# Mixture-of-experts, gate and projections as three float32r products in place of one float32 product

**Profile.** How to read it: one execution, slowest core, us unless ns; L and a number is a source line. 1 busy time by engine, 2 the same in 40 slices (tenths; PEclk the granted TensorE clock), 3 DMA queues, 4 the chain that set the end, 5 groups by cost and what they waited for, 6 DMA issues and landing times.

```text
span 2909.5 us, 61832 instructions
## 1 busy us (share of the span) xinstructions
PE 2659.7 (91%) x27180; PEld 1104.8 (38%) x27180; DVE 813.2 (28%) x1722; ACT 2061.6 (71%) x1553; POOL 177.1 (6%) x86
## 2 busy tenths in 40 slices
PE   6999787878786999999999999999999999999977
PEld 3555433333333333333333333333333333333336
DVE  4555667576765000100010001000100010001047
ACT  2333102020203999999999999999999999999950
POOL 2101003030303000000000000000000000000011
PEclk9999888888887999999999999999999999999999
DMA  3000103030305310210011102001111000000222
GB/s 118 29 29 29 43 8 123 7 123 7 109 7 107 71 19 18 45 37 18 11 24 23 33 18 45 15 11 20 29 38 33 18 16 15 11 11 17 96 78 72
DMA packets 101213, 115.03 MB, mean 40 GB/s; under 512 B 12553, under 2 KB 79379, under 8 KB 100883
## 3 DMA queue, kind: packets, MB, share of 16 engines
q1 hardware_dynamic: 99653, 110.21, 14.8%
q10 hardware_dynamic: 1302, 1.05, 0.1%
HBM read 68.78 MB, written 42.43 MB: 38 GB/s over the span
## 4 chain that ended last, share of the span: by engine, by line
PE 36%; issue 27%; ACT 26%; DVE 11%; SPq 0%; DMA 0%; DVEq 0%; POOL 0%; ACTq 0%; POOLq 0%
ACT room L1036 24%; PE ps L800 9%; PE ps L807 7%; PE ps L587 7%; PE ps L731 7%; PE ps L660 2%; PE ps L568 2%; DVE room L1345 1%; PE ps L700 1%; ACT room L914 1%; PE ps L893 1%; DVE room L1144 1%; DVE room L1398 1%; DVE room L1188 1%; DVE ln_stats L1123 1%
## 5 line engine op out<-in xcount | busy, mean ns | idle before, releaser
L1036 ACT ACTIVATE room<-ps 128x1536 f32<-128x1536 f32 (+1 forms) x1280 | 1849.5, 1541 | 27.8 <-PE ps L800 27.8
L800 PE MATMUL ps<-room 99*32 99x512 bf16 x16384 | 1107.1, 380 | 54.9 <-DMA room<-shq 20.5
L807 PE MATMUL ps<-room 128*32 128x512 f32 x8192 | 1060.5, 593 | 9.5 <-DVE room L1398 8.4
L800 PEld LDWEIGHTS ps<-room 99*32 99x32 bf16 x16384 | 402.9, 95 | 1010.5 <-ACT room L1036 617.7
L1398 DVE COPY room<-ps 128x512 f32<-128x512 f32 x32 | 22.1, 692 | 1712.4 <-PE ps L807 1712.4
L914 ACT ACTIVATE room<-ps 128x1024 f32<-128x1024 f32 (+2 forms) x81 | 74.3, 933 | 562.2 <-PE ps L568 534.3
L587 PE MATMUL ps<-room 128*128 128x512 f32 x640 | 305.2, 634 | 49.5 <-DVE room L1281 27.8
L807 PEld LDWEIGHTS ps<-room 128*32 128x32 f32 x8192 | 245.4, 110 | 229.7 <-DVE room L1398 21.2
L731 PE MATMUL ps<-room 128*128 128x512 f32 x512 | 227.3, 601 | 8.4 <-DVE room L1330 8.4
L587 PEld LDWEIGHTS ps<-room 128*128 128x128 f32 x640 | 128.1, 205 | 211.0 <-issue 177.9
L568 PE MATMUL ps<-ident,room 128*128 128x128 f32 (+2 forms) x650 | 101.4, 308 | 91.0 <-DVE room L1144 49.6
(11 more groups left out here) (126 smaller groups left out, 1033.5 us busy)
## 6 DMA issues: line engine op xcount, KB each, us to landing
room<-q_parts SPq DMA_DIRECT2D x192, 64.0 KB
room<-k_parts SPq DMA_DIRECT2D x24, 384.0 KB
room<-in_L_attn_x SPq DMA_DIRECT2D x16, 512.0 KB, 3.9
v_scratch<-room SPq DMA_DIRECT2D x8, 1024.0 KB, 4.9
room<-v_scratch SPq DMA_DIRECT2D x8, 1024.0 KB, 9.4
attn_scratch<-room SPq DMA_DIRECT2D x256, 32.0 KB, 1.9
room<-attn_scratch SPq DMA_DIRECT2D x16, 512.0 KB, 7.6
k_parts<-room SPq DMA_DIRECT2D x48, 128.0 KB, 3.2
```

The lines of the kernel that those rows point to most:

```text
L800: mm = pe.matmul(ps[VW * c:VW * (c + 1), bank_of(n) + i, :], k_sb[par][0:QKROWS, h, keys], q_sb[j][0:QKROWS, h, :], start=True, stop=True)
L807: mm = pe.matmul(ps[VW * h:VW * (h + 1), ACC, :], v_sb[par][:, t, h * VW:(h + 1) * VW], prob[:, place(t * GH + h), :], start=(t == 0), sto ...
L1036: act.activation(prob[:, ring:ring + SIZES[n], :], ps[:, bank:bank + SIZES[n], :], ACT.Exp, scale=DK ** -0.5).then_inc(exp_s, 1)
```

**Timings so far.**

| what | value |
|---|---|
| time, median of 3 | 2911.58 us |
| profiled execution: time / span | 2911.35 / 2909.5 us |
| busy: TensorE / VectorE / ScalarE / GpSimd | 2659.7 / 813.2 / 2061.6 / 177.1 us |
| one pass of the second stage (640 to 780 us): TensorE / VectorE busy of 140 us | 117.78 / 92.72 us |
| granted clock in that stretch | 0.89 |
| expert products (L731), 487 to 1040 us | 169.4 us busy, 7.5 us idle before them |
| projections and retrieval (L587), same stretch | 89.5 us busy, 32.8 us idle before them |
| values (L757), same stretch | 21.7 us busy |
| gate (L700), same stretch | 21.5 us busy, 5.1 us idle before them |

**Computes.**

```python
x = x + _L0_attn_ref(_layernorm(x), ...)      # test-time memory: gradients, one update, retrieval
# _L0_ffn_ref, on _layernorm(x)
gate_logits = softmax(x @ gate_w + gate_b)     # 8 experts
selected = (gate_logits >= 0.1)
weights = gate_logits * selected
weights = weights / sum(weights)               # 1 where the sum is 0
for e in range(8):
    out = out + weights[:, e:e+1] * (x @ expert_w[e] + expert_b[e])
# _L1_attn_ref, on _layernorm(x), 16 heads of 16
q = x @ Wq + bq;  k = x @ Wk + bk;  v = x @ Wv + bv   # rotary on q and k, softmax attention, @ Wo
x = x + _L1_ffn_ref(_layernorm(x))             # x @ sign(weight).T
```

**Change tried.** Each float32 operand is split into a high part, rounded to float32r by a copy, and a low part, the difference, also float32r. A product becomes three: high x high, high x low (weights), low x high. The activation's high part is the copy out of PSUM (ScalarE, as before) and the low part a new VectorE subtraction. The weights are split by GpSimd: the gate ahead of the first stage, the experts in eight pieces between GpSimd's work of that stage (its loop is unrolled), the projections at the start of the second stage. The gate is computed by token at once; its copy and its turning are gone. The expert banks are used in another order (n + 2). `c_zs` shares the buffer of `c_s`.

```diff
+                def by_token(dst, j, s, high, low):
+                    cols = slice(s * P, (s + 1) * P)
+                    for k in range(KH):
+                        pe.matmul(dst, xh[j][:, k, cols], high(k), start=(k == 0), stop=False)
+                        pe.matmul(dst, xh[j][:, k, cols], low(k), start=False, stop=False)
+                    for k in range(KH):
+                        i = pe.matmul(dst, xl[j][:, k, cols], high(k), start=False, stop=(k == KH - 1))
+                    return i
+
                 def gate(j):
-                    pe.wait_ge(C["xnT"], it * 4 + (j + 1))
-                    for k in range(KH):
-                        i = pe.matmul(ps[0:E, j, :], gate_w[:, k, :], c_xnT[j][:, k, :], start=(k == 0), stop=(k == KH - 1))
-                    i.then_inc(C["gateT"], 1)
-                def gate_by_token(j):
+                    pe.wait_ge(C["xlow"], it * 4 + (j + 1))
                     for s in range(ST):
-                        i = turn(ps[:, 2 + j, s * E:(s + 1) * E], lgT[j][:, s * P:(s + 1) * P], k=E)
+                        i = by_token(ps[:, j, s * E:(s + 1) * E], j, s, lambda k: gwh[:, k, :], lambda k: gwl[:, k, :])
                     i.then_inc(C["gate"], 1)
...
-                        if j == 0 and n == 1:
-                            gate_by_token(1)
+                        if j == 0 and n == 2:
+                            gate(1)
...
-                        for k in range(KH):
-                            if j == 0 and n == 0 and k == KH - 1:
-                                done("lgT", 1)
-                            i = pe.matmul(ps[:, n % 4, :], c_xnT[j][:, k, s * P:(s + 1) * P],
-                                          ew[:, k, 2 * p:2 * p + 2, :].rearrange("p e n -> p (e n)"), start=(k == 0), stop=(k == KH - 1))
-                        i.then_inc(C["moe_mm"], 1)
+                        by_token(ps[:, (n + 2) % 4, :], j, s, lambda k: ewh[:, k, 2 * p:2 * p + 2, :].rearrange("p e n -> p (e n)"),
+                                 lambda k: ewl[:, k, 2 * p:2 * p + 2, :].rearrange("p e n -> p (e n)")).then_inc(C["moe_mm"], 1)
...
                 def project(n, j, i):
-                    feature_major(n, w1p["kq"[i]], c_xnT[j]).then_inc(C["rope_mm"], 1)
+                    pe.wait_ge(w1p_s, 1 + 12)
+                    w = "kq"[i]
+                    for m in range(KH):
+                        cols, dst = slice(m * P, (m + 1) * P), ps[:, 2 * n + m, :]
+                        for k in range(KH):
+                            pe.matmul(dst, w1h[w][:, k, cols], xh[j][:, k, :], start=(k == 0), stop=False)
+                            pe.matmul(dst, w1l[w][:, k, cols], xh[j][:, k, :], start=False, stop=False)
+                        if m == 0:
+                            pe.wait_ge(C["xlow"], it * 4 + (j + 3))
+                        for k in range(KH):
+                            mm = pe.matmul(dst, w1h[w][:, k, cols], xl[j][:, k, :], start=False, stop=(k == KH - 1))
+                    mm.then_inc(C["rope_mm"], 1)
...
# ScalarE
-                    copy(c_xnT[j], pair(2 + j)).then_inc(C["xnT"], 1)
-                    ready("gateT", j)
-                    copy(lgT[j], ps[0:E, j, :]).then_inc(C["lgT"], 1)
+                    copy(xh[j][:], pair(2 + j)).then_inc(C["xnT"], 1)
...
# GpSimd
+            def split(w, high, low, tmp, n):
+                pool.tensor_copy(tmp, w).then_inc(split_s, 1)
+                pool.wait_ge(split_s, 2 * n + 1)
+                pool.tensor_tensor(low, w, tmp.bitcast(F32), ALU.subtract).then_inc(split_s, 1)
+                pool.wait_ge(split_s, 2 * n + 2)
+                pool.tensor_copy(high, w).then_inc(w1p_s, 1)
...
-            with pool.Fori(0, NC // 2) as it:
+            for it in range(NC // 2):
                 for n, s in ((1, s1), (2, s2)):
                     for j in range(2):
                         pool.wait_ge(B[f"u{n}"], it * 2 + (j + 1))
                         pool.tensor_tensor(s[j], s[j], zs[j], ALU.subtract).then_inc(B[f"d{n}"], 1)
+                    split_experts(2 * it + n - 1)
...
# VectorE
+                def low_part(n, j, bank_pair):
+                    def run():
+                        dve.wait_ge(C["xnT"], it * 4 + n + 1)
+                        dve.tensor_tensor(xl[j][:], pair(bank_pair), xh[j][:].bitcast(F32), ALU.subtract).then_inc(C["xlow"], 1)
+                    return run
...
-                    layer_norm(C["ln"], it * 4 + j, j, [c_x[j]], [c_xn[j]], C["xn"])
+                    layer_norm(C["ln"], it * 4 + j, j, [c_x[j]], [c_xn[j]], C["xn"], between=low_part(0, 0, 2) if j == 1 else None)
+                low_part(1, 1, 3)()
...
-                    layer_norm(C["ln"], it * 4 + (2 + j), j, [c_x[j]], [c_xn[j]], C["xn"])
+                    layer_norm(C["ln"], it * 4 + (2 + j), j, [c_x[j]], [c_xn[j]], C["xn"], between=low_part(2, 0, 3) if j == 1 else None)
...
+                    if j == 0 and i == 1:
+                        low_part(3, 1, 3)()
```

More of the change, by code:

```diff
@@ L24 @@
 BF16 = mybir.dt.bfloat16
+F32R = mybir.dt.float32r
 I32 = mybir.dt.int32
@@ L114, in build @@
         PH = 49240
+        at_room = (nc.sbuf_base + 31) // 32 * 32
         room = sb("room", [P, PH])
@@ L130, in take, with rounded @@
             return a
+        def rounded(name, shape, at=None):
+            if at is None:
+                at = used[0]
+                used[0] += int(np.prod(shape))
+                assert used[0] <= PH, used[0]
+            return nc.alloc_sbuf_tensor_at(name, [P, *shape], F32R, offset=at_room + 4 * at)
         def two(shape, dt=F32, parts=P):
@@ L136, in build @@
         used[0] = PH - (3 * KH * D + 2 * D)
-        w1p = {n: take([KH, D]) for n in ("q", "k")}
-        w1 = {"v": take([KH, D])}
+        at_w1 = {}
+        w1p, w1 = {}, {}
+        for n in ("q", "k", "v"):
+            at_w1[n] = used[0]
+            (w1 if n == "v" else w1p)[n] = take([KH, D])
+        w1h = {n: rounded(f"w1_high_{n}", [KH, D], at_w1[n]) for n in at_w1}
         eb = take([D], parts=E)
@@ L142, in build @@
         ew = take([KH, E, D])
+        ewh = rounded("experts_high", [KH, E, D], 0)
         w0 = {n: take([KH, D]) for n in ("k", "q", "v", "1", "2")}
@@ L146, in build @@
         assert used[0] <= GH * T // 2, "keys are loaded here when the last experts are done"
+        gate_w = take([KH, E])
+        gwh, gwl = rounded("gate_high", [KH, E]), rounded("gate_low", [KH, E])
+        at_lr = used[0]
         wlrb = take([KH, P])
-        gate_w = take([KH, E])
         brow = take([D], parts=len(BIAS))
+        w1l = {"v": rounded("w1_low_v", [KH, D], at_lr)}
         GC = 4
@@ L160, in build @@
         gcol = two([4, 1])
+        EC = CH
+        split_tmp = take([EC]).bitcast(F32R)
+        at_ewl = at_w1["q"] - KH * E * D
+        ewl = rounded("experts_low", [KH, E, D], at_ewl)
+        assert used[0] <= at_ewl
         wffn, wlt = (a.rearrange("p k t -> p (k t)")[:, 0:KH * D].rearrange("p (k n) -> p k n", k=KH) for a in zs)
@@ L171, in build @@
         c_x = two([ST, D])
-        c_xnT, c_s, c_zs, c_h = (two([KH, CH]) for _ in range(4))
+        xh = [rounded(f"x_high_{j}", [KH, CH]) for j in range(2)]
+        xl = [rounded(f"x_low_{j}", [KH, CH], used[0] + j * KH * CH) for j in range(2)]
+        c_s, c_h = (two([KH, CH]) for _ in range(2))
+        c_zs = c_s
         c_xn = [a.rearrange("p a b -> p (a b)").rearrange("p (s d) -> p s d", s=ST) for a in c_h]
@@ L177, in build @@
         red = [[take([ST, 1]) for _ in range(5)] for _ in range(2)]
-        wT = two([CH], parts=E)
-        lgT = wT
         nq = two([CH], parts=H)
+        wT = [a[0:E, :] for a in nq]
         used[0] = max(used[0], FIRST_GROUP)
@@ L185, in build @@
         parts_q = [[take([KH, CH], BF16) for _ in range(3)] for _ in range(2)]
+        w1l.update({n: rounded(f"w1_low_{n}", [KH, D]) for n in ("q", "k")})
+        assert used[0] <= at_ewl, (used[0], at_ewl)
         k_sb, v_sb = ([None, None] for _ in range(2))
@@ L221, in pair_tm @@
             return pair(n).rearrange("p a b -> p (a b)").rearrange("p (s d) -> p s d", s=ST)
-        w_in, late_in, w1p_s = sem("w_in"), sem("late_in"), sem("w1p")
+        w_in, late_in, w1p_s, split_s = sem("w_in"), sem("late_in"), sem("w1p"), sem("split")
         one_s, z_s, prep_s, lr_w2t_s, bcol_s, sgn_s = (sem(n) for n in (
@@ L243, in build @@
             "z1", "s1", "zs1", "h1", "z2", "s2", "zs2", "r", "rT", "x1",
-            "ln", "xn", "xT", "xnT",
-            "gateT", "lgT", "gate", "lg", "mx", "lgm", "ex", "soft", "w",
+            "ln", "xn", "xT", "xnT", "xlow",
+            "gate", "lg", "mx", "lgm", "ex", "soft", "w",
             "moe_mm", "moe", "wTp", "wT", "ebp", "x2",
@@ L676, in _ @@
             pe.wait_ge(upd_s, 2)
-            pe.wait_ge(w1p_s, 1)
+            pe.wait_ge(w1p_s, 1 + 9)
             with pe.Fori(0, NC // 2) as it:
@@ L712, in _ @@
                 pe.wait_ge(C["xn"], it * 4 + 2)
-                done("lgT", 0)
```

(32 more changed lines are left out.)

**After the run.** New time over old: 1.0049, so close to no change.

The kernel after the change takes 2924.51 us (median of 5 runs, 2922.55 to 2926.28) against 2911.48 us before in the same comparison: ratio 1.0049, 95% interval 1.0035 to 1.0063. It is slower by about 13 us; 2876 us had been forecast.

A forecast was written before the change was run, and what follows sets the result against it. The prediction took TensorE's expert products to set the pace in the second stage: 2911.6 - 41 (experts) + 8 (GpSimd's splits) = 2878, less 2 at the gate, gives 2876 us, 2856 to 2894 in 8 of 10 cases.

The forecast's parts named there:

- A float32r product of 512 columns costs 0.218 us: Second stage, TensorE's expert products: estimated 0.218 us each, six to a unit, 1.31 us a unit against 1.74 before.
- The strongest way to a slower kernel: Expert products: float32r at float32's 0.435 us, a unit 2.61 us, 111 us more, about 3022 us; chance of slower 0.09.
- Only 24 of the 32 units of a pass are on the path: Second stage: 8 units fill banks before VectorE evicts, TensorE waiting 1.61 us each chunk; a faster TensorE doesn't move that date.
- The experts save 24 x 0.43 x 4 = 41 us: Second stage before attention: 24 counting units, 0.43 us less each, over four passes, 41 us saved.
- The gate is about even, with 2 us off the sum for it: Second stage's gate: copy and turns go, two VectorE subtractions and 48 small products come; about even, 2 us off.
- The shorter projections gain 1.5 us a pass, the two subtractions take it back: After the experts, where VectorE's rotary work sets the pace: 1.5 us gained a pass, cancelled by two further subtractions.
- 8 us for GpSimd's splits: Twelve weight splits on GpSimd slow VectorE's operations beside them: 8 us charged, most of it in the first stage.
- Four passes of about 138 us each: Second stage, before attention: its assumed length, four passes of about 138 us each.

**Why the prediction was wrong.**

The main cause: the expert products did become cheaper, by 27.3 us as measured with the experts alone put back to float32, but the work added around them cost more, 40 us. Three costs, each taken away by itself, make up most of it: the eight splits of the expert weights on GpSimd between VectorE's work of the first stage (10.3 us: with the splits ahead of the stage the kernel took 2914.24 us instead of 2924.51), the float32r projections with their low parts (11.6 us: with the projections back in float32 it took 2912.92 us), and TensorE at half its clock after longer waits (10.4 us: with ten unused products in the wait of each chunk it took 2914.1 us). With all three gone it took 2888.92 us. The rest lies in the stretch up to the first expert eviction, where the gate is: 9.9 us by the traces, not taken away by a run. Part of the clock's 10.4 us is lost gain of the experts' own products: with float32 experts in the same surroundings the expert stretches were only 5.4 us longer than before the change. So these four don't have to add up to 40.

Set against the prediction, over the four passes of the second stage: the expert stretches (from a chunk's first expert eviction until the chunk is complete, two in a pass) gave 18 us, not 41; the stretch with the gate cost 9.9, where 2 were to be won; the rotary stretch (from the first rotary operation to ScalarE's table load behind the last rotary work) cost 11.8, where gain and cost were to cancel; the first stage cost 10.4, not 8. That is 23 + 12 + 12 + 2, or 49 us, and the kernel is 48.5 us above the forecast.

Point by point:

- A float32r product of 512 columns costs 0.218 us, a unit (six of them) 1.31 us, 0.43 less than before: right in kind, too large in size. The starts of the products are 0.23 us apart and a unit takes 1.38 to 1.39 us; a float32 unit takes 1.72 us, not the 1.74 of the prediction. The gain is 0.33 us a unit. Over 24 units of a pass that is 8 us, not 10.3. The strongest way to a slower kernel, a float32r product at 0.435 us, did not happen; the kernel got slower in another way. The Trainium skill, "FP8 and Floating Point Precision", section "TensorE Precision Notes", has a true float32 product take four passes; the trace agrees roughly, 0.86 us at full clock against 0.23 for one float32r product. Its page "TensorE: Matmul & The Clock Gate", section "Back-to-back issue gap", puts the isolated gap of a 512-column product at about 0.216 us at the full clock, and the pace in a stream of weight loads and products at about 0.131 us; here, in such a stream, it is 0.23, and the measurement decides.
- Only 24 of the 32 units of a pass are on the path, since a faster TensorE doesn't move VectorE's first eviction: right. VectorE began on chunk 1 7.23 us after chunk 0 was complete in both kernels, and where the full clock held, an expert stretch shrank from 25.42 to 21.45 us, 12 times 0.33. (On chunk 0 VectorE began later, by the gate's stretch below.)
- The experts save 24 x 0.43 x 4 = 41 us: this step failed, by what it left out. It took the clock of the kernel before (1.00 in both stretches) for granted. The faster TensorE fills its four banks sooner and waits 2.91 us where it waited 1.61, and after that its products start 0.43 us apart instead of 0.23 for some 3 us. The 1.61 us were also taken for both chunks; the first one waited 0.90 us before and 1.90 after. The two stretches of a pass took 23.05 and 23.42 us where they had taken 25.42 and 25.41, so 3.5 of the 8 us of a pass were lost. With the waits filled by unused products they took 21.74 and 22.14 us at a granted clock of 1.00, and the kernel gained 10.4 us. The lower clock didn't vanish there: in the third pass it moved ahead of the wait, where TensorE has time.
- The gate is about even, with 2 us off the sum for it: it was not. The stretch up to the first eviction grew by 4.0 us in the first pass and 2.0 in each other, 9.9 us in all. By the trace, two things stand there. The low part of chunk 0 is in the middle of VectorE's layer norm of chunk 1: it waits 0.62 us for ScalarE's copy and takes 1.23 us, and the layer norm ends 1.7 us later. And TensorE's 24 gate products of chunk 0 wait for that low part and take 5.1 us at the lower clock, which holds the turning of chunk 1 for another 0.8 us. This was read from the trace and not isolated by a run, so taking the low part out of the layer norm alone may not bring the 2 us back.
- The shorter projections gain 1.5 us a pass, the two subtractions take it back: the sum was not even but a loss. It charged VectorE's time for each subtraction (1.2 us by the trace), and there the one of chunk 1 cost nothing; it overlooked the wait that goes with it: TensorE stood 3.61 us for the low part of chunk 1, which VectorE computes only behind the rotary work of chunk 0, the keys of chunk 1 came late, and VectorE then ran dry for 3.32 us. The rotary stretch grew by 2.5 to 3.4 us a pass; with the projections in float32 it was 25.05 us again. That run took out subtraction and wait together; that the wait is the larger part is read from the trace.
- 8 us for GpSimd's splits: the mechanism was right and the size nearly. The first stage grew by 10.4 us, and moving the splits ahead of it made that zero. Moving them behind it gave only 6.1 us back, since the first pass of the second stage then took 7 us longer to its first eviction.
- Four passes of about 138 us each: a pass took 143.0 us (the first) and 146.8 us (the others). No term of the sum hangs on it.

Not settled: how much of the lower clock comes from the gate's 48 small products a pass and how much from the waits. With float32 experts in otherwise the same kernel the first expert stretch was still 1.5 us longer than before the change in three of the four passes. TensorE waited 2.67 us there, where it had waited 0.90, so in that chunk the longer wait is not the faster products' doing. In the first pass it waited as long (2.68 us), and its clock didn't fall in the stretch behind; the length of the wait alone doesn't decide.

**What to carry to other kernels.**

A cheaper product on the engine that sets the pace pays only between two dates of the other engines: list those dates first, then ask what the bounding engine does in the wait that grows, since a longer wait can also lower its clock for the work behind it. Charge new small operations by who waits for them, not by their duration; a 1.2 us subtraction placed behind other work on VectorE held TensorE for 3.6 us. One-time preparation of weights on GpSimd belongs where VectorE is idle: the same eight splits cost 10 us between the operations of a stage and nothing ahead of it.

**What the runs showed of the hardware.**

- At the full clock, float32r products of 512 columns with a new 128x128 stationary operand each start 0.23 us apart, against 0.215 us for a quarter of a float32 product (0.86 us); at the half clock both need 0.43 us. So three float32r products save 20% of one float32 product at full clock (0.69 against 0.86 us), and 25% at half (1.28 against 1.72 us).
- Work that is of no use made the kernel faster: 80 unused products in TensorE's waits, 10.4 us less. Where the lower clock fell ahead of a wait instead of behind it, it cost nothing: such expert stretches took 21.5 us instead of 23 without any unused product.
- VectorE's 128x512 operation with two SBUF inputs took 1.74 us beside GpSimd's split against 0.69 us alone, and GpSimd's cast 1.60 against 0.61.
